# Experts layer: routing re-ordered into a pipeline over 16 groups, products in groups of 256 rows with a split contraction

## The chip, the cores and the metric

One core of one Trainium2 chip runs the whole program, one launch. The metric is device time in microseconds (us), the median of several executions. TensorE is PE in the profile, its weight loads PEld, VectorE DVE, ScalarE ACT, GpSimd POOL, SyncE SP; SP does nothing but load registers, wait and issue transfers here.

## The reference, cut to what matters

The model is a tower of two layers. The change touches only its last part, a mixture of experts over 8192 tokens (T) of 192 features (D), 8 experts of hidden width 768, each token going to its two best experts:

```python
h = h + _L1_ffn_ref(_layernorm(h, axis=-1), ln_gamma, ln_beta, router_w, w1, w2)

# _L1_ffn_ref, TOP_K = 2
residual = hidden_states
tokens = _layernorm(hidden_states, ln_gamma, ln_beta).reshape(T, D)
logits = tokens @ router_w                      # [8192, 8]
probs = softmax(logits)
topw, topi = jax.lax.top_k(probs, TOP_K)        # weights then divided by their sum
gates = zeros.at[arange(T)[:, None], topi].set(topw)
h = silu(einsum('td,edf->etf', tokens, w1))     # [8, T, 768]
y = einsum('etf,efd->etd', h, w2)
return residual + einsum('te,etd->td', gates, y)
```

All products are in fp32; TensorE takes an fp32 product in two passes, so the trace counts two matmul instructions for each one in the code. The kernel computes each token for its two experts alone.

## The kernel before, in words

`experts_stage` (L2236) runs four blocks one after the other; a block starts when every engine has ended the one before. Tokens are in tiles of 128 (P), 64 tiles in all, 4 tiles (TT) to a group of 512 (SEQ), 16 groups.

- `turned_norm` (L979, called with `twice=True`): for each group the outer layer norm, the residual sum into `H`, the second norm, eight transposes of a 128x96 piece on TensorE (L1108), two ScalarE copies that apply gamma and beta (L1124) into `xT`, and a store of the normalised rows to `x_rows` in DRAM.
- `route` (L2521): logits for all tokens, softmax, the two best, and the rank of each (token, expert) pair among those of its expert, for all 64 tiles in one run of 128x512 VectorE operations. The result is a slot number for each pair; each expert's slots are padded to whole groups of 512. GpSimd then scatters the row number of each pair to its slot (L2733: 128 indirect transfers, 128 rows of 4 bytes each), and SP reads the list back.
- `slot_products` (L2274): 40 groups of 512 slots, of one expert each. GpSimd gathers the group's rows (L2338, four indirect transfers) and later scatters its results to `y_rows` (L2350, four). TensorE turns the rows (L2381, 8 transposes), takes the first product (L2393: for each of six 128-wide pieces of the hidden layer two matmuls of K = 96, N = 512) and the second (L2404: 24 matmuls of N = 192). ScalarE takes the silu between them (L2430), VectorE scales the turned rows (L2446) and copies the result out of PSUM (L2454). TensorE's order in a turn for group g is first(g+1), turn_x(g+2), second(g).
- In the same block SP has, per turn, one `value_load` of the expert's number (L2306), the load of `w1` for group g+2 (L2309, 576 KB) behind a wait for first(g), and the load of `w2` for g+2 (L2312, 576 KB) behind a wait for second(g). SP issues in this order, so what stands behind a wait is issued after it.
- `combine_experts` (L2473) reads `y_rows` and adds the two results of each token with their gates.

Nothing but the code's order and its semaphores sets the order of the work; there is no planner.

## Time and profile before

| what | us |
| --- | --- |
| median of 3 runs (lowest to highest) | 5625.52 (5624.44 to 5627.29) |
| the profiled execution | 5627.54 |
| its span in the trace | 5625.7 |
| mean granted TensorE clock of the span, as a share of full speed | 0.894 |
| `turned_norm`, first ScalarE/TensorE/VectorE work to its last store | 113.2 |
| `route` | 244.5 |
| `slot_products`, block start to the start of combine | 796.5 |

The profiled execution was 1.9 us longer outside its span than inside (5627.54 against 5625.7), and 2.0 us above the median. The norm, the routing and the products stand in the last fifth of the span, from 4393.5 us (the experts' first transfer) to 5550.7 us (combine's first read); everything before and behind is the same code in both kernels. Times in the rows below are from the span's start. In a row of a timeline the first number is the start, the second how long the work took, and "x24" that it is 24 instructions of one kind; behind it, in brackets, the engine's idle time before and what ended it.

### The profile page before, as it was taken

Reading aid. Unit: us, or ns where it says so; the run is one execution under the profiler, and the core shown is the slowest. Engines: PE = TensorE matmul, PEld = TensorE weight load, DVE = VectorE, ACT = ScalarE, POOL = GpSimd, SP = SyncE. Lnnn points to the kernel's source line nnn. Section 1 sums busy time; section 2 is a strip of 40 time slices with the busy share of each in tenths; the row PEclk is TensorE's granted clock in tenths of the full one; section 3 lists DMA queues with packets and bytes.
Section 4 is the critical chain, followed back from the end, with each engine's and each line's share of the span. In section 5 each row is a group of like instructions: output and inputs, shape, how many; then the busy total and the mean of one; then the engine's idle time right before and its main releaser. Section 6 shows DMA issues by size and latency. Waiting matters only on the chain. (4 is left out here: it accounts for less than half of the span.)

```text
span 5625.7 us, 82593 instructions
## 1 busy us (share of the span) xinstructions
PE 4538.4 (81%) x24812; PEld 2586.4 (46%) x24812; DVE 2799.6 (50%) x4899; ACT 2290.5 (41%) x3727; POOL 1440.1 (26%) x1427
## 2 busy tenths in 40 slices
PE   4679999966999995878859779999998331999993
PEld 3323333422333333256636557777776200667672
DVE  4978888487888845334430234444444720111113
ACT  2536666253666643256622135444544100111110
POOL 6710000063000001022210033333332236344441
PEclk7879999987999997589969889999999565999996
DMA  6632222044222200001010000000000101333445
GB/s 89 182 95 77 76 79 64 0 142 128 77 79 79 76 8 5 1 2 45 22 31 0 0 8 1 2 1 1 1 1 1 39 11 29 99 101 101 109 98 158
DMA packets 374109, 298.06 MB, mean 53 GB/s; under 512 B 57997, under 2 KB 359488, under 8 KB 373952
## 3 DMA queue, kind: packets, MB, share of 16 engines
q1 hardware_dynamic: 342976, 251.73, 15.9%
q0 software_dynamic: 22528, 37.85, 3.4%
q10 hardware_dynamic: 8448, 6.29, 0.4%
q8 instruction: 110, 1.80, 0.1%
q14 instruction: 47, 0.39, 0.0%
HBM read 195.29 MB, written 99.26 MB: 52 GB/s over the span
## 5 line engine op out<-in xcount | busy, mean ns | idle before, releaser
L796 DVE TENSOR_REDUCE att_neg_max<-att_s_ps 128x1 f32<-128x512 f32 x1536 | 995.8, 686 | 196.7 <-PE att_s_ps L610 189.7
L738 ACT ACTIVATE att_probs<-att_st_ps 128x1024 f32<-128x1024 f32 x768 | 750.2, 1016 | 405.5 <-PE att_st_ps L673 405.4
L610 PE MATMUL att_s_ps<-main_H 96*128 96x512 bf16 x1536 | 556.6, 395 | 98.2 <-DVE att_neg_max L796 62.8
L673 PE MATMUL att_st_ps<-main_H 99*128 99x512 bf16 x1536 | 460.7, 382 | 12.9 <-DMA main_H<-att_max_rows 6.2
L2393 PE MATMUL slots_hid_ps<-slots_xT,slots_w 96*128 96x512 f32 x960 | 420.8, 595 | 0.0
L610 PEld LDWEIGHTS att_s_ps<-main_H 96*128 96x128 bf16 x1536 | 132.9, 97 | 610.7 <-DVE att_neg_max L796 509.3
L654 PE MATMUL att_o_ps<-att_probs,att_v_sb 128*32 128x512 f32 x3072 | 410.1, 606 | 1.4 <-ACT att_probs L738 1.4
L2157 POOL TENSOR_TENSOR sets_shifted<-sets_logits,sets_high 128x768 f32<-128x768 f32 x64 | 209.9, 3280 | 750.1 <-DVE sets_high L2213 750.1
L2430 ACT ACTIVATE slots_hid<-slots_hid_ps 128x512 f32<-128x512 f32 x240 | 143.3, 597 | 617.6 <-PE slots_hid_ps L2393 617.6
L771 POOL CAST att_max_parts<-att_neg_max 128x16 bf16<-128x16 f32 x96 | 18.8, 196 | 1215.9 <-DVE att_neg_max L796 1215.9
L2404 PE MATMUL slots_out_ps<-slots_w,slots_hid 128*128 128x192 f32 x1920 | 318.7, 326 | 1.3 <-DVE slots_y L2454 1.3
L2062 ACT ACTIVATE sets_outer_t<-sets_ring 128x512 f32<-128x512 f32 x384 | 222.4, 597 | 235.1 <-PE sets_ring L1951 235.1
L2404 PEld LDWEIGHTS slots_out_ps<-slots_w,slots_hid 128*128 128x128 f32 x1920 | 311.1, 190 | 2.0 <-issue 2.0
L2393 PEld LDWEIGHTS slots_hid_ps<-slots_xT,slots_w 96*128 96x128 f32 x960 | 182.2, 191 | 212.5 <-issue 212.5
L2446 DVE TENSOR_SCALAR slots_xT<-slots_turned_ps,experts_gamma_beta 96x512 f32<-96x512 f32 x80 | 61.0, 802 | 416.6 <-PE slots_turned_ps L2381 416.6
L913 PE MATMUL dense_out_ps<-dense_staged,tok_wf 128*128 128x512 f32 x576 | 251.4, 599 | 16.0 <-ACT dense_staged L900 16.0
L1951 PE MATMUL sets_ring<-main_idn,sets_outer 128*128 128x128 f32 x1536 | 234.5, 282 | 17.3 <-ACT sets_outer_t L2062 17.3
L473 PE MATMUL proj_v_ps<-tok_wv,proj_staged 128*128 128x384 f32 x256 | 127.1, 657 | 113.1 <-DVE proj_v_sb L507 113.1
L2350 POOL DMA_INDIRECT y_rows<-slots_y,slots_index_out x160 | 156.4, 978 | 206.4 <-DVE slots_y L2454 169.8
L1963 PE MATMUL sets_v_ps<-sets_outer_t,sets_wv 128*32 128x128 f32 x3072 | 203.6, 279 | 0.7 <-ACT sets_outer_t L2062 0.6
L1951 PEld LDWEIGHTS sets_ring<-main_idn,sets_outer 128*128 128x128 f32 x1536 | 167.7, 141 | 76.8 <-issue 38.1
L673 PEld LDWEIGHTS att_st_ps<-main_H 99*128 99x128 bf16 x1536 | 137.5, 98 | 120.7 <-ACT att_probs L738 32.6
(312 smaller groups left out, 7952.2 us busy)
## 6 DMA issues: line engine op xcount, KB each, us to landing
slots_w<-in_L_ffn_w_dram SPq DMA_DIRECT2D x80, 576.0 KB, 5.3
main_H<-q_parts SPq DMA_DIRECT2D x576, 64.0 KB, 2.2
main_H<-k_parts SPq DMA_DIRECT2D x576, 64.0 KB, 2.2
v_rows<-proj_v_sb SPq DMA_DIRECT2D x96, 256.0 KB, 3.1
att_v_sb<-v_rows SPq DMA_DIRECT2D x96, 256.0 KB, 2.9
q_parts<-main_H SPq DMA_DIRECT2D x96, 192.0 KB, 2.3
k_parts<-main_H SPq DMA_DIRECT2D x96, 192.0 KB, 2.6
combine_y<-y_rows SPq DMA_DIRECT2D x32, 384.0 KB, 4.5
```

The lines of the kernel that those rows point to most:

```text
L610: pe.matmul(s_ps[:, m % 2, :], q_sb[0:96, s, h, P * q:P * q + P], k_sb[0:96, s, h, :], start=True, stop=True).then_inc(s_done, 1)
L654: last = pe.matmul(o_ps[PAD * h:PAD * h + PAD, :], v_sb[:, s, t, PAD * h:PAD * h + PAD], probs[:, t % 2, h, :], start=(t == 0), stop=(t == ...
L673: last = pe.matmul(st_ps[:, h, :], k_sb[0:ROWS, s, h, P * t:P * t + P], q_sb[0:ROWS, s, h, :], start=True, stop=True)
L738: act.activation(probs[:, t % 2, 2 * half:2 * half + 2, :], st_ps[:, 2 * half:2 * half + 2, :], ACT.Exp, scale=SCALE).then_inc(exp_done, 1)
L796: dve.tensor_reduce(neg_max[:, s % 2, h, q:q + 1], s_ps[:, m % 2, :], AX.X, ALU.max, negate=True).then_inc(s_read, 1)
L913: last = pe.matmul(out_ps[:, half, m, :], wf[:, g, P * m:P * m + P], staged[:, half, g, :], start=(g == 0), stop=(g == NG - 1))
L1951: last = pe.transpose(bank(OT[k])[:, P * m:P * m + P], outer[:, q % 2, 2 * k + m // 2, P * (m % 2):P * (m % 2) + P], idn[:, :])
L1963: last = pe.matmul(v_ps[j:j + PAD, g, :], wv[:, m, :], outer_t[:, q % 2, 2 * h + m, :], start=(m == 0), stop=(m == 1))
L2062: act.activation(dst, src, ACT.Copy).then_inc(ring_copied, counted(number))
L2157: pool.tensor_tensor(shifted[:, :, :], logits[:, :, :], high[:, :].unsqueeze(2).to_broadcast([P, NH, SETS]), ALU.subtract).then_inc(shifte ...
L2393: last = pe.matmul(hid_ps[:, at, :], w1_sb[:, c, k, P * m:P * m + P], xT[:, c, k, :], start=(k == 0), stop=(k == 1))
L2404: last = pe.matmul(out_ps[:, k // 2, D * (k % 2):D * (k % 2) + D], hid[:, c, m, P * k:P * k + P], w2_sb[:, c, m, :], start=(m == 0), stop= ...
```

## The change

Before, norm and routing were two blocks and all slot numbers were known before the first row moved. Now one block, `dispatch` (L2268), runs a pipeline over the 16 groups of 512 tokens: norm of the group, transposes, logits, choice, rank (by a running count `seen`), slot numbers, and the scatter of the group's rows themselves, each to its slot in `x_slots`: 8 indirect transfers of 128 rows of 260 floats (192 features, features 128 to 191 once more, the row's number, padding). Each expert has a region of its own (`CAP` = 8448 rows). Behind the last group SP reads the 8 counts into registers and fills the rest of each expert's last group with empty rows (8 transfers, and 8 more for spare groups); a table says of each product group which expert it has and where it begins (`group_base`). The second norm's variance comes from the first's by five small GpSimd operations (`powers`).

`slot_products` (L2623) now has 72 groups of 256 rows. SP loads a group's rows by one plain transfer (L2672, 260 KB), where GpSimd gathered them. Features 0 to 127 are one matmul with K = 128; features 128 to 191, which each row has twice, lie on partitions 0 to 63 and 64 to 127 after the transposes, so that two matmuls of K = 64 for two pieces of the hidden layer stand on the two halves of the array and write to different PSUM banks. `combine_experts` is the same.

The core of the diff, with the lines of the code after as the profile will name them:

```diff
+def dispatch(...):                       # L2268; inner functions, a call for each group g
+            @block.sync                  # L2335
+                sp.wait_ge(table_set, 1)
+                for e in range(E):
+                    count = sp.value_load(counts_i[0:1, e:e + 1], min_val=0, max_val=TOKENS)
+                    sp.dma_start(x_slots[bass.ds(count + e * CAP, SLOT_ROWS), :]..., fill[:, e, :, :]).then_inc(filled, 16)
...
+            @block.gpsimd
+                pool.memset(rows[...], 0.0); pool.memset(fill[...], 0.0)     # 4160 and 8320 floats per partition
+                def scatter(g):
+                    half = g % 2
+                    pool.wait_ge(slots_ready, g + 1)
...
+                    for n in range(2):
+                        for k in range(TT):
+                            pool.indirect_dma_start(x_slots[:, :], bass.IndirectOffsetOnAxis(ap=slots[:, half, n, k:k + 1]...),
+                                                    rows[:, half, n, k, :], None).then_inc(scattered[half], 16)
+                powers(0)
+                powers(1)
+                for g in range(GROUPS):
+                    if g + 2 < GROUPS:
+                        powers(g + 2)
+                    scatter(g)
...
+            @block.tensor
+                turn(0)
+                score(0)
+                for g in range(GROUPS):
+                    if g + 1 < GROUPS:
+                        turn(g + 1)
+                        score(g + 1)
+                    rank(g)
...
+            @block.scalar
+                def scale_rows(g):
+                    half = g % 2
...
+                    if g >= 2:
+                        act.wait_ge(scattered[half], 16 * 2 * TT * (g // 2))
+                    for n in range(2):
+                        for k in range(TT):
+                            act.activation(rows[:, half, n, k, 0:D], once[:, half, k, :], ACT.Copy, scale=rstd2[:, half, k:k + 1])
...
+            @block.vector
+                def slot_numbers(g):
+                    dve.wait_ge(ranked, g + 1)
+                    step(dve.tensor_tensor(place[:, :, :], ranks..., regions, ALU.add))
+                    for n in range(2):
+                        step(dve.tensor_tensor(equal[:, :, :], masks[n][:, :, :], place[:, :, :], ALU.mult))
+                        step(dve.tensor_reduce(slots_f[:, n, :], equal[:, :, :], AX.X, ALU.add))
...
+                    dve.tensor_copy(slots[:, half, :, :], slots_f[:, :, :]).then_inc(slots_ready, 1)
...
+                for g in range(GROUPS):
+                    shift(g)
+                    if g + 2 < GROUPS:
+                        statistics(g + 2)
+                    if g + 1 < GROUPS:
+                        normalise(g + 1)
+                    choose(g)
+                    slot_numbers(g)
...
 def slot_products(...):
                 def turn(g, c):                                     # SP
-                    e = expert(g + 2)
+                    e, base = expert(g + 2), base_of(g + 2)
+                    sp.wait_ge(turned_done, g + 1)
+                    sp.wait_ge(out_indexed, g + 1)
+                    load_rows(base, c)
                     sp.wait_ge(hid_done, g * M + M)
                     load_first(e, c)
                     sp.wait_ge(out_done, g + 1)
                     load_second(e, c)
...
-                    for m in range(M):                              # PE, first
-                        for k in range(2):
-                            last = pe.matmul(hid_ps[:, at, :], w1_sb[:, c, k, P * m:P * m + P], xT[:, c, k, :], ...)
+                    for p in range(PASSES):
+                        banks = hid_banks(j, p)
...
+                        for odd in range(2):
+                            m = 2 * p + odd
+                            pe.matmul(banks[:, odd, :], w1_sb[:, c, P * m:P * m + P], xT[:, c, 0, :], start=True, stop=False)
+                        for odd in range(2):
+                            rows = slice(REST * odd, REST * odd + REST)
+                            pe.matmul(banks[:, odd, :], w1_rest[rows, c, p, :], xT[rows, c, 1, :], start=False, stop=True)
...
```

In `dispatch` TensorE has no counterpart before. Its order around two groups is this; the names are the tile written and the tiles read: L2413 is `turn` of the next group, L2423 its `score`, L2433 and L2434 `rank` of the group itself.

```order
L2413 MATMUL disp_turned<-main_idn,disp_rows 96x128 x8
L2423 MATMUL disp_logits<-disp_router,disp_xT 128x8 x8
L2433 MATMUL disp_ranks<-disp_both,disp_known 128x32
L2434 MATMUL disp_ranks<-disp_seen,disp_known 128x32
L2413 MATMUL disp_turned<-main_idn,disp_rows 96x128 x8
```

So the rank of a group, from which its slot numbers come, stands behind the transposes and the logits of the next group. ScalarE's order around two groups in the same block is this; L2482 is the exponential of a group, L2462 the scaling of the next group's rows (twice four), L2477 the copies of the turned rows with gamma and beta, L2469 the doubling of the last features.

```order
L2482 ACTIVATE disp_exps<-disp_left 128x32
L2462 ACTIVATE disp_rows<-disp_once,disp_rstd 128x192 x8
L2477 ACTIVATE disp_xT<-disp_turned,experts_gamma_beta 96x512 x2
L2469 ACTIVATE disp_rows<-disp_rows 128x4x64 x2
L2482 ACTIVATE disp_exps<-disp_left 128x32
```

The exponential of a group stands ahead of the scaling, and the scaling ahead of everything of the next group. In the loop of the products this is SP's turn before, with the semaphores that it waits for:

```order
L2306 TENSOR_LOAD experts_group_expert
L2306 ISA x2
L2317 ISA
L2309 ISA [waits slots_hid_done]
L2309 DMA slots_w<-in_L_ffn_w_dram 96x2x768
L2312 DMA slots_w<-in_L_ffn_w_dram 128x6x192 [waits slots_out_done]
```

And this is SP's order after, from one load of `w2` to the next load of `w1`; the reads of the expert's number and of the group's base, and the load of the rows, stand between them:

```order
L2682 DMA slots_w<-in_L_ffn_w_dram 128x6x192 [waits slots_out_done]
L2666 ISA
L2666 TENSOR_LOAD experts_group_expert
L2666 ISA x2
L2669 REGISTER_ALU
L2669 TENSOR_LOAD experts_group_base
L2669 ISA x2
L2672 ISA [waits slots_out_indexed,slots_turned_done]
L2672 DMA slots_x<-x_slots 128x520
L2690 ISA
L2676 ISA [waits slots_hid_done]
L2676 DMA slots_w<-in_L_ffn_w_dram 128x768
```

So the rows of group g+2 and then its `w1` (this load and two smaller ones, L2679) are issued behind the load of `w2` that waits for second(g-1). TensorE's order in the loop of the products before, from the last piece of the first product to the second product:

```order
L2393 MATMUL slots_hid_ps<-slots_xT,slots_w 128x512 x2
L2378 ISA
L2381 MATMUL slots_turned_ps<-main_idn,slots_x 96x128 x8
L2399 REGISTER_ALU
L2404 MATMUL slots_out_ps<-slots_w,slots_hid 128x192 x24
```

And after, from the last two pieces on (L2768 is K = 128, L2771 the two halves with K = 64):

```order
L2768 MATMUL slots_hid_ps<-slots_xT,slots_w 128x256 x2
L2771 MATMUL slots_hid_ps<-slots_xT,slots_w_rest 128x256 x2
L2750 ISA
L2752 ISA
L2755 MATMUL slots_turned_ps<-main_idn,slots_x 128x128 x4
L2774 ISA
L2775 ISA
L2777 REGISTER_ALU
L2780 MATMUL slots_out_ps<-slots_w,slots_hid 128x192 x12
```

The transposes of the rows of g+2 still stand between the first product of g+1 and the second of g, with half the work on either side of them; full and half-height matmuls alternate three times in a group.

## Rows read from the trace of the kernel before

**Rows 1.** Stretches: busy us (instructions) of each engine, granted clock, DMA share, GB/s.

```profile
2300.00:2400.00 100.00, 100.00 (x107) 22.26 (x108) 20.09 (x27) 17.45 (x26) 0.00 (x0) 0.50 0.00 0
4396.50:4509.70 113.20, 31.00 (x128) 23.15 (x128) 103.03 (x432) 23.05 (x32) 33.46 (x33) 0.50 0.16 56
4509.70:4754.20 244.50, 41.76 (x134) 11.38 (x134) 30.22 (x78) 10.02 (x17) 122.68 (x128) 0.58 0.03 4
4754.20:5550.70 796.50, 763.79 (x3200) 529.14 (x3200) 101.88 (x160) 144.58 (x241) 325.37 (x400) 0.98 0.38 99
4771.50:5532.90 761.40, 760.12 (x3185) 526.03 (x3184) 99.33 (x156) 143.30 (x240) 311.37 (x383) 1.00 0.38 99
```

**Rows 2.** Groups of L2733: count, busy us, mean ns, idle before, releasers.

```profile
L2733 POOL DMA_INDIRECT slot_rows<-route_known,route_slots x128 | 122.7, 958 | 117.5 <-DVE route_slots L2709 72.2 <-issue 45.2
```

**Rows 3.** Timeline where the scatter of row numbers starts.

```profile
4575.73 0.20 DVE L2709 CAST route_slots<-route_slots_f 128x64 int32<-128x64 f32 x1
...
4576.82 1.10 POOL L2733 DMA_INDIRECT slot_rows<-route_known,route_slots  x1 [72.24 <-DVE route_slots L2709]
```

**Rows 4.** Timeline of TensorE, one turn of the products.

```profile
4803.09 10.46 PE L2393 MATMUL slots_hid_ps<-slots_xT,slots_w 96*128 96x512 f32 x24
4813.39 1.04 PE L2381 MATMUL slots_turned_ps<-main_idn,slots_x 128*96 128x128 f32 x8
4814.27 7.97 PE L2404 MATMUL slots_out_ps<-slots_w,slots_hid 128*128 128x192 f32 x48
4822.07 1.45 PE L2393 MATMUL slots_hid_ps<-slots_xT,slots_w 96*128 96x512 f32 x3
```

**Rows 5.** SP's waits in the products: us, times, longest.

```profile
SPq L2312 <- PE slots_out_ps L2404: 650.2, 38, 18.4
```

**Rows 6.** Timeline of GpSimd where the products start.

```profile
4743.75 0.96 POOL L2733 DMA_INDIRECT slot_rows<-route_known,route_slots  x1 [0.30 <-issue]
4754.24 0.19 POOL L2334 COPY slots_index<-experts_tokens 128x4 int32<-128x4 int32 x1 [9.53 <-POOLq L2577]
```

**Rows 7.** DMA issues of the whole span: count, KB each, median us to landing.

```profile
att_v_sb<-v_rows SPq DMA_DIRECT2D x96, 256.0 KB, 2.9
...
y_rows<-slots_y,slots_index_out POOLq DMA_INDIRECT x160, 3.4
slot_rows<-route_known,route_slots POOLq DMA_INDIRECT x128, 4.7
```

**Rows 8.** Operations of the old norm: count, busy us, mean ns, idle before.

```profile
L1089 POOL TENSOR_TENSOR moe_norm_rstd<-moe_norm_var,moe_norm_power 128x4 f32<-128x4 f32 x32 | 33.4, 1042 | 74.6 <-DVE moe_norm_var L1048 74.6
```

**Rows 9.** ScalarE's copies of L2071: ns min/median/max.

```profile
L2071 ACT ACTIVATE sets_v<-sets_logits_ps x64: 322/324/325, 3260.9 to 4299.3; 128x192 f32<-128x192 f32 x64
```

**Rows 10.** Timeline of TensorE, a group's transposes in the old norm.

```profile
4410.65 1.94 PE L1108 MATMUL moe_norm_turned<-main_idn,moe_norm_rows 128*96 128x128 f32 x8 [17.82 <-DVE moe_norm_rows L1051]
```

**Rows 11.** Timeline of ScalarE behind them.

```profile
4412.73 1.44 ACT L1124 ACTIVATE moe_xT<-moe_norm_turned,experts_gamma_beta 96x512 f32 x2 [21.60 <-PE moe_norm_turned L1108]
```

**Rows 12.** Timeline of TensorE in the stage ahead, matmuls of few columns.

```profile
4370.44 2.77 PE L2035 MATMUL sets_out_ps<-sets_v_diag,sets_probs_t 128*128 128x34 f32 x12 [0.64 <-ACT sets_probs_t L2062]
```

**Rows 13.** GpSimd's memset of L1848: ns min/median/max.

```profile
L1848 POOL MEMSET sets_qk<- x1: 5222/5222/5222, 3240.1 to 3240.1; 128x6144 f32 x1
```

**Rows 14.** SP's queue around a second product's end.

```profile
4803.28 0.39 SPq L2312 DMA_DIRECT2D slots_w<-in_L_ffn_w_dram  x1
4804.61 0.32 SPq L2309 DMA_DIRECT2D slots_w<-in_L_ffn_w_dram  x1
```

**Rows 15.** Transfers of L2312 to landing.

```profile
DMA to landing us min/median/max: 4.1/4.5/10.2
```

**Rows 16.** Timeline of TensorE, full and 32-column tiles in turn.

```profile
3800.43 0.63 PE L1963 MATMUL sets_v_ps<-sets_outer_t,sets_wv 128*32 128x128 f32 x8
3800.99 0.66 PE L1951 MATMUL sets_ring<-main_idn,sets_outer 128*128 128x128 f32 x4
3801.57 0.41 PE L1963 MATMUL sets_v_ps<-sets_outer_t,sets_wv 128*32 128x128 f32 x4
```

More of the change, by code:

```diff
@@ L2359, in _, with four @@
-                gather(0, 0)
-                gather(1, 1)
-                later_gather(2, 0, 1)
-                later_gather(3, 1, 1)
-                with pool.Fori(2, PAIRS) as it:
-                    for c in range(2):
-                        later_gather(it * 2 + c, c, it)
-                        scatter(it * 2 + (c - 4), c, it - 2)
-                for pair in (PAIRS - 2, PAIRS - 1):
-                    for c in range(2):
-                        scatter(pair * 2 + c, c, pair)
+                def four(it, first, last):
+                    for j in range(4):
+                        c = j % 2
+                        if not (last and j >= 2):
+                            pair = it * 2 + (j // 2 + 1)
+                            if not (first and j < 2):
+                                pool.wait_ge(stored[c], pair * (16 * SK) - 16 * SK)
+                            numbers(it * 4 + (j + 2), c, (j + 2) % 4, pair)
+                        scatter(it * 4 + j, c, j)
@@ L2398, in second @@
+                def second(g, c, pair, start=False):
                     pe.wait_ge(w2_in[c], pair * 16 + 16)
-                    pe.wait_ge(func_done, g * M + M)
-                    if not (isinstance(g, int) and g == 0):
-                        pe.wait_ge(out_copied, g * 2)
-                    for k in range(TT):
+                    pe.wait_ge(func_done, g * PASSES + PASSES)
+                    if not start:
+                        pe.wait_ge(out_copied, g - 1)
+                    for k in range(SK):
@@ L2411, in _, with four @@
[L2411 to L2420 removed]
+                def four(it, start, last):
+                    for j in range(4):
+                        g = it * 4 + j
+                        c = j % 2
+                        if not (last and j == 3):
+                            first(g + 1, (j + 1) % 4, it * 2 + (j + 1) // 2)
+                        if not (last and j >= 2):
+                            turn_x(g + 2, c, it * 2 + (j // 2 + 1))
+                        second(g, c, it * 2 + j // 2, start and j < 2)
@@ L2422, in _, with function @@
+                turn_x(0, 0, 0, True)
+                turn_x(1, 1, 0)
+                first(0, 0, 0, True)
+                four(0, True, False)
+                with pe.Fori(1, TURNS - 1) as it:
+                    four(it, False, False)
+                four(TURNS - 1, False, True)
             @block.scalar
             def _(act):
-                def function(g, c):
-                    if not (isinstance(g, int) and g < 2):
+                def function(g, j, start):
+                    c = j % 2
+                    if not (start and j < 2):
@@ L2438, in _, with scale @@
+                for j in range(4):
+                    function(j, j, True)
+                with act.Fori(1, TURNS) as it:
+                    for j in range(4):
+                        function(it * 4 + j, j, False)
             @block.vector
             def _(dve):
-                def scale(g, c):
+                def scale(g, c, start=False):
                     dve.wait_ge(turned_done, g + 1)
-                    if not (isinstance(g, int) and g < 2):
+                    if not start:
```

666 lines of the change are left out of this document (368 added, 298 removed).

## The prediction

> **What bounds the kernel now.** I read the stretches first, because the share of the whole span says nothing of the three stages that change. In the old norm VectorE is busy 103.03 of 113.2 us; TensorE runs at half clock there (0.50, that is 1.2 GHz). In the routing no engine is: GpSimd is busy 122.68 of 244.5 us [rows 1], all of it in 128 scatters that cannot start until the slot numbers of all tokens stand. The reader should see GpSimd's 72.2 us of waiting for VectorE's slot numbers, and then 45.2 us between the scatters, so (122.7 + 45.2) / 128 = 1.31 us for each [rows 2]. In the products TensorE is busy 760.12 of 761.40 us at full clock (1.00, 2.4 GHz) [rows 1]: it is the bound. One turn of it lasts 4822.07 - 4803.09 = 18.98 us, of which the first product takes 10.30 (24 passes of .429), eight transposes .88 (.11 each) and the second product 7.80 (48 passes of .1625) [rows 4]. SP waits 650.2 us in 38 waits for the second product [rows 5]; so transfers now wait for TensorE, and TensorE for no transfer. From the first transfer of the stage (4393.5) to the products' block is 360.7 us, and the products' block takes 796.5. Those are the two sums to replace; combine has no edit.
>
> **Dispatch: the loop.** Overlapping norm, routing and scatter could save most of 360.7 us if the slowest engine set the pace. Per group VectorE would need some 6.4 us for the norm (103.03 / 16, more than it now does, since the second norm's statistics go) [rows 1] and about 35 small operations at .20 [rows 3], 14 us in all; GpSimd 8 x 1.31 = 10.5 for the scatters [rows 2], two powers of 1.04 [rows 8] and three smaller operations, 14 us. But the orders of TensorE and ScalarE close a loop. The rank of group g stands behind the logits of g+1; those need the rows of g+1; ScalarE may only write them when the scatter of g-1 has landed, as `rows` has two halves; and that scatter needs the slot numbers of g-1. So from slot numbers to slot numbers there is one serial chain:
> - hand-over to GpSimd, cast's end to first scatter: 4576.82 - 4575.93 = .9 [rows 3];
> - seven further scatters to issue, 7 x 1.31 = 9.2 [rows 2], and the last one's landing. 128 rows of 768 bytes land in 3.4, rows of 4 bytes in 4.7, a plain load of 256 KB in 2.9 [rows 7]; rows of 1040 bytes are nearest to the first, 3.4 (2.9 to 4.7);
> - four scalings of 128x192. The trace has .32 without a scale per partition [rows 9] and .72 for 512 columns with scale and bias per partition (half of the pair) [rows 11]; near the first, .42, so 1.7; then eight transposes at half clock, 1.94 [rows 10], with the hand-over 3.7 together. The other four scalings run beside them;
> - two copies, 1.5 [rows 11];
> - eight matmuls for logits and two for ranks, 20 passes of few columns. Twelve such passes take 2.77, .23 each [rows 12]: 4.6;
> - six small VectorE operations for the slot numbers at .20 [rows 3] with their own waits: 1.4.
>
> Sum .9 + 9.2 + 3.4 + 3.7 + 1.5 + 4.6 + 1.4 = 24.7 us. With the bounds of the landing and .1 more or less at each hand-over it is 22.5 to 26.5. The rest of VectorE's group work (14 us) lies beside the scatter and its landing (13.5); if it did not fit, it would add what is over. There are 14 such turns (groups 1 to 14): 346 us.
>
> Ahead of them: GpSimd's memsets of 4160 and 8320 floats per partition at 5222 ns / 6144 = .85 ns [rows 13] are 10.6 us, and `powers` stand behind them, 2 x 1.04 [rows 8] plus three small ones, 3.0. Then rows, transposes, copies and 16 passes of group 0 (3.7 + 1.5 + 3.7 = 8.9), softmax's first step and the exponential (3), the same 8.9 for group 1, which stands ahead of rank(0), and rank and slot numbers, 2.3, with hand-overs 1.3: 38 us. Behind them: the scatters of groups 14 and 15, .9 + 15 x 1.31 = 20.6 to the last issue; then the landing alone (3.4) or what lay between the last scatter and the products before, 10.5 [rows 6]. Counts and fills run beside the scatter. I take the middle, 27 (24 to 31).
>
> Dispatch: 38 + 346 + 27 = 411 against 360.7, **+50 us**, with 375 to 445 as its ends.
>
> **Products: TensorE's part.** 72 groups of 256 are 18432 rows against 20480. A pass of 256 columns is half of .429 [rows 4], .215; K = 128 or 96 makes no difference in columns. First product: 12 passes of K = 128, 2.6; 12 passes of K = 64, which are 1.3 if the two halves of the array run at once and 2.6 if not; transposes .44; second product 24 x .1625 = 3.9. No row has matmuls on halves. The nearest is a stage with 32-column tiles: eight passes on column tiles take 3800.99 - 3800.43 = .56, four full ones .58 [rows 16], where .11 a pass [rows 4] would be .44 for four full ones and .88 for eight in line. So tiles do run two at once, and going there and back costs (.56 - .44) + (.58 - .44) = .26. Three such trips in a group make the first product 2.6 + 1.3 + .8 = 4.7 (3.9 without them; 6.0 if the halves don't pair), and TensorE's turn 4.7 + .44 + 3.9 = 9.1 (8.3; 10.3). Trips alone are 72 x .8 = 58 us of TensorE's time. The page "TensorEngine Tiling (Array Packing)" of the Trainium skill, section "Key Properties", says that a change of the tiling mode drains TensorE, which speaks against the change; the .26 agrees, and without such a drain TensorE's turn would be 8.3. In my forecast neither sets the pace, because of the next part.
>
> **Products: the rows come late.** SP issues in order: `w2` for g+1 behind second(g-1), two `value_load`s, the rows of g+2. TensorE wants these right behind first(g+1). Count from the end of second(g-1): `w2` leaves at .19 (4803.28 - 4803.09) [rows 4, 14]; with one `value_load` the next load left 1.33 later [rows 14]. The second costs between 0 and .94 (1.33 less the .39 of the issue); I take .5. So the rows leave at 2.0. Their 260 KB land 2.9 later as 256 KB do [rows 7], at 4.9, if `w2` does not disturb them; if they stand behind all of it, `w2` lands at .19 + 4.5 = 4.7 [rows 15] and 260 KB more take 1.3 (by (4.5 - 2.9) us for 320 KB more), 6.0. `w2` is issued 1.8 us ahead and is not done by then, so I am nearer to the upper, 5.9. TensorE is ready at 4.7 and waits. Turn: 5.9 + .1 + .44 + 3.9, with hand-over **10.4 us**. `w1` of g+2, issued behind the rows, has until 10.4; by the same rate it lands at about 9.
>
> Products: 4.7 for first(0), 70 turns of 10.4, two turns without rows 12.6, and what stands outside the turns. Before this was 796.5 - 40 x 18.98 = 37.3; four gathers of 1.3 us ahead of the first group become one load, 32. Sum 4.7 + 728 + 12.6 + 32 = 777, **-19 us**.
>
> Together +31: 5627.5 + 31 = 5658.6 for an execution like the profiled one, which lies 2 us above the median: **5656**.
>
> **Rivals.** A measurement of this kernel can tell about 0.2%, 11 us, from no change.
> - *The forecast*, 0.50, own range 5615 to 5700 (both stages' bounds). Where the halves don't pair, so that half of the edit does not do what it says, TensorE's turn is 10.3 and the time the same: that is inside it.
> - *The rows land in time*, 0.20, on the faster side. For it: 2.9 us for 256 KB is a median of a stage with other traffic; the products' queues are busy only .38 of the time [rows 1]. Against: `w2` is just then in the same queues. It decides when rows land before 5.3 after second's end and the halves pair. At 4.9 the turn is 9.4, 70 us less, 5586; at 4.7 TensorE is the bound, 9.1, 91 us less, 5565. The page "DMA: Bandwidth & Descriptors" of the Trainium skill, section "Anatomy of one DMA — SWDGE (gpsimd) path", fits 2.0 us plus bytes / 436e3, which gives 260 KB an estimate of 2.6 us and this case fully; the row of 2.9 is for SP's own loads and decides.
> - *The loop is not closed*, 0.05: if scaling does not wait long (a landing that is nearly free, scatters that go faster), GpSimd's 14 us set the pace: 14 x 10.5 = 147 less, 5510. Against it speak the two orders.
> - *Rows later still*, 0.20: behind all of `w2` and then with their own 2.9, 4.7 + 2.9 = 7.6, turn 12.1, 119 us more, 5775; half way 5715. For it: `w2` landed up to 10.2 late [rows 15].
> - *TensorE's clock falls*, 0.05: it was at 0.50 through 100 us in which its smaller tiles kept it busy 100.00 of 100.00 [rows 1], so being busy alone does not hold it. Passes at 1.2 GHz take about twice as long; the turn would be over 17, and the time above 6000.
>
> **Numbers.** The likeliest is 5656. 5560 to 5745 leaves out the unclosed loop, the clock, and the last third of the late rows, under 2 in 10. Faster by over 0.2%: the rows in time, the open loop and the lowest part of the forecast, 0.31; within it 0.11; slower 0.58.
>
> **What would show it.** Dispatch: ScalarE's scaling (L2462) waits for the scatter's landing in each turn of about 24.7 us, GpSimd idle 10 or more between two groups; the block is about 411 us long. Products: TensorE's transposes (L2755) wait for `slots_x` some 1.2 us in each turn of 10.4, at clock 1.00. I am wrong if these waits go to another engine, if the halves cost more than 6 us in the first product, or if the turn is under 9.5.

## The result and the profile after

The change makes the kernel slower: 5676.63 us median (5673.15 to 5680.11, 4 runs) against 5626.12 (5624.44 to 5627.29, 4 runs), a ratio of 1.009 with a 95% interval of 1.0074 to 1.0106. The profiled execution has a span of 5678.3 us, 52.6 more than before.

Where these 52.6 us lie follows from three points in time: the stage's first transfer in SP's queue (4398.5 after, 4393.5 before), the first work of the products (4792.9, a transfer of SP; before 4754.2, a copy on GpSimd [rows 6], 1.0 us ahead of SP's first transfer there) and combine's first read (5603.7, 5550.7). Norm and routing take 394.4 us in place of 360.7, **+33.7**; the products 810.8 in place of 796.5, **+14.3**; combine -.4. The other 5.0 lie ahead of the stage, in code that is the same; the stage's start moves as much from run to run (4393.8 and 4401.7 in two runs of one kernel, below).

These are stretches of the changed kernel, with the columns of [rows 1]: the new routing block, the products, and two parts of the products.

```profile
4398.50:4792.90 394.40, 103.43 (x450) 93.36 (x450) 162.26 (x788) 82.48 (x208) 187.69 (x211) 0.50 0.15 56
4792.90:5603.70 810.80, 697.56 (x3744) 536.96 (x3744) 111.75 (x216) 130.26 (x217) 151.99 (x216) 0.97 0.50 146
5110.00:5260.00 150.00, 127.00 (x637) 100.48 (x638) 19.62 (x38) 21.50 (x36) 25.50 (x37) 0.92 0.46 133
5400.00:5500.00 100.00, 89.94 (x498) 69.31 (x497) 14.92 (x29) 16.41 (x28) 19.46 (x28) 1.00 0.51 148
```

In the routing block no engine is busy half of the time: something goes round in a loop. In the products TensorE has 697.56 us of work, where it had 763.79 in this stretch before, yet the stretch is longer. So the edit did cut TensorE's busy time by 66 us, and waits took that and 14 us more.

**One turn of the routing**, first ScalarE's timeline of the changed kernel:

```profile
4448.59 2.87 ACT L2462 ACTIVATE disp_rows<-disp_once,disp_rstd 128x192 f32<-128x192 f32 x8 [12.65 <-DMA x_slots<-disp_rows,disp_slots]
4452.11 1.44 ACT L2477 ACTIVATE disp_xT<-disp_turned,experts_gamma_beta 96x512 f32<-96x512 f32 x2 [0.65 <-PE disp_turned L2413]
...
4472.57 2.88 ACT L2462 ACTIVATE disp_rows<-disp_once,disp_rstd 128x192 f32<-128x192 f32 x8 [12.58 <-DMA x_slots<-disp_rows,disp_slots]
```

Then TensorE's, between the two:

```profile
4450.13 1.94 PE L2413 MATMUL disp_turned<-main_idn,disp_rows 128*96 128x128 f32 x8 [16.10 <-ACT disp_rows L2462]
4453.60 3.58 PE L2423 MATMUL disp_logits<-disp_router,disp_xT 96*128 96x8 f32 x16 [1.53 <-ACT disp_xT L2477]
4457.04 0.61 PE L2433 MATMUL disp_ranks<-disp_both,disp_known 128*128 128x32 f32 x2
```

And GpSimd's, with the last scatter of one group, the first of its powers, and the first scatter of the next group:

```profile
4445.69 0.96 POOL L2391 DMA_INDIRECT x_slots<-disp_rows,disp_slots  x1 [0.30 <-issue]
4446.66 1.05 POOL L2372 TENSOR_TENSOR disp_rstd<-disp_var,disp_power 128x4 f32<-128x4 f32 x1
...
4460.19 1.10 POOL L2391 DMA_INDIRECT x_slots<-disp_rows,disp_slots  x1 [10.47 <-DVE disp_slots L2582]
```

The reader can walk the loop: last scatter issued (4445.69), landed, scaling starts (4448.59), transposes (4450.13), copies (4452.11), logits (4453.60), ranks (4457.04), slot numbers, next scatter (4460.19), where GpSimd had waited 10.47 us. ScalarE's scaling starts 4472.57 - 4448.59 = 23.98 us after the one before; the median from one group's first scatter to the next group's is 23.9. In 10 of the 14 turns the profile names a small operation of GpSimd's `powers` as what ended ScalarE's wait. That operation is of a later group and had not to be waited for. The times settle it: in 13 of the 14 turns the scaling starts .16 us behind the landing of the last scatter of two groups earlier, and once .44 behind it.

**One turn of the products**, TensorE's timeline of the changed kernel:

```profile
5103.88 1.03 PE L2768 MATMUL slots_hid_ps<-slots_xT,slots_w 128*128 128x256 f32 x4
5104.84 0.70 PE L2771 MATMUL slots_hid_ps<-slots_xT,slots_w_rest 64*128 64x256 f32 x4
5105.47 1.13 PE L2768 MATMUL slots_hid_ps<-slots_xT,slots_w 128*128 128x256 f32 x4
...
5109.95 0.66 PE L2755 MATMUL slots_turned_ps<-main_idn,slots_x 128*128 128x128 f32 x4 [1.03 <-DMA slots_x<-x_slots]
5110.45 4.07 PE L2780 MATMUL slots_out_ps<-slots_w,slots_hid 128*128 128x192 f32 x24
5114.35 1.03 PE L2768 MATMUL slots_hid_ps<-slots_xT,slots_w 128*128 128x256 f32 x4
```

SP's queue in the same turn, and the times of all loads of the rows (L2672) to landing:

```profile
5104.07 0.39 SPq L2682 DMA_DIRECT2D slots_w<-in_L_ffn_w_dram  x1
5106.03 0.33 SPq L2672 DMA_DIRECT2D slots_x<-x_slots  x1
```

```profile
DMA to landing us min/median/max: 2.7/3.9/5.7
```

The turn is 5114.35 - 5103.88 = 10.47 (median of all turns 10.75). The first product ends at 5.04 into it; the rows were issued at 2.15 (at 2.5 in every other turn) and the transposes start at 6.07, after 1.03 us of waiting. TensorE's waits over the whole stage, each with us in all, times, and the longest:

```profile
PE disp_turned L2413 <- ACT disp_rows L2462: 243.8, 16, 16.4
PE slots_turned_ps L2755 <- DMA slots_x<-x_slots: 120.7, 71, 23.0
```

Before, TensorE waited for no transfer inside the turns; now it does in nearly each. And it pays for it once more: between 5110 and 5260 the granted clock falls to 0.92 on average. A second product there:

```profile
5145.62 5.75 PE L2780 MATMUL slots_out_ps<-slots_w,slots_hid 128*128 128x192 f32 x24
```

It took 5.75 us, where the same 24 passes took 4.07 above: some of its passes take .32 us in place of .16, which is the lower clock of 1.2 GHz, right behind a wait of 2.11 us for rows. Ten turns between 5097 and 5270 have such a stretch. They were 12 to 13.7 us long, and each began behind a wait of 1.5 to 2.9 us for rows, where the median wait of the stage is 1.3. They make the mean turn 10.96.

### The profile page after: what moved, and what is told of

Its sections match the earlier page's. It is cut to its first block and busy times, and to the rows that moved or that the text cites. A ratio compares the mean times of both kernels' runs of the same rounds, so it can differ in the third digit from the quotient of the medians.

```text
span 5678.3 us, 85476 instructions
## 1 busy us (share of the span) xinstructions
PE 4506.8 (79%) x25544; PEld 2655.2 (47%) x25544; DVE 2839.0 (50%) x5233; ACT 2325.6 (41%) x3862; POOL 1298.7 (23%) x1293
## 3 DMA queue, kind: packets, MB, share of 16 engines
q10 hardware_dynamic: 8448, 6.29, 0.4%
## 5 line engine op out<-in xcount | busy, mean ns | idle before, releaser
L673 PE MATMUL att_st_ps<-main_H 99*128 99x512 bf16 x1536 | 460.9, 383 | 13.7 <-DMA main_H<-att_max_rows 6.2
L2811 ACT ACTIVATE slots_hid<-slots_hid_ps 128x512 f32<-128x512 f32 x216 | 129.0, 597 | 665.1 <-PE slots_hid_ps L2771 665.1
L2827 DVE TENSOR_SCALAR slots_xT<-slots_turned_ps,slots_affine 128x256 f32<-128x256 f32 x144 | 71.6, 539 | 476.1 <-PE slots_turned_ps L2755 476.1
L2780 PE MATMUL slots_out_ps<-slots_w,slots_hid 128*128 128x192 f32 x1728 | 306.6, 336 | 0.0
L2780 PEld LDWEIGHTS slots_out_ps<-slots_w,slots_hid 128*128 128x128 f32 x1728 | 293.2, 198 | 0.3 <-issue 0.3
L2724 POOL DMA_INDIRECT y_rows<-slots_y,slots_index_out x144 | 138.5, 962 | 460.1 <-DVE slots_y L2834 427.8
L2768 PE MATMUL slots_hid_ps<-slots_xT,slots_w 128*128 128x256 f32 x864 | 238.4, 399 | 0.0
L2413 PE MATMUL disp_turned<-main_idn,disp_rows 128*96 128x128 f32 x128 | 31.0, 424 | 243.8 <-ACT disp_rows L2462 243.8
```

The lines of the kernel that those rows point to most:

```text
L673: last = pe.matmul(st_ps[:, h, :], k_sb[0:ROWS, s, h, P * t:P * t + P], q_sb[0:ROWS, s, h, :], start=True, stop=True)
L2768: pe.matmul(banks[:, odd, :], w1_sb[:, c, P * m:P * m + P], xT[:, c, 0, :], start=True, stop=False)
L2780: last = pe.matmul(out_ps[:, c, D * k:D * k + D], hid[:, c, m, P * k:P * k + P], w2_sb[:, c, m, :], start=(m == 0), stop=(m == M - 1))
```

## The experiments

Each kernel ran beside the kernel before on the same chip, and its ratio is to the time of that one there (5628 to 5631 us; the change's own 5626). The stages' lengths are taken as above, from the same three points. The last column has the median turn of a group in us, in the routing and in the products.

| kernel | median us | ratio (95%) | routing | products | turns: routing, products |
| --- | --- | --- | --- | --- | --- |
| before | 5626.12 | 1 | 360.7 | 796.5 | -, 18.98 for 512 rows |
| the change | 5676.63 | 1.009 (1.0074 to 1.0106) | 394.4 | 810.8 | 23.9, 10.75 |
| rows ahead | 5573.40 | 0.990 (0.9883 to 0.9916) | 395.1 | 700.4 | 23.9, 9.37 |
| values first | 5608.90 | 0.9961 (0.9946 to 0.9977) | 395.5 | 736.1 | 23.9, 9.84 |
| three buffers | 5537.84 | 0.9833 (0.9817 to 0.985) | 257.9 | 803.6 | 14.1, 10.78 |
| rank first | 5578.80 | 0.9905 (0.9883 to 0.9926) | 291.8 | 816.3 | 16.5, 10.76 |
| both | 5430.25 | 0.9648 (0.9632 to 0.9664) | 258.1 | 700.7 | 14.1, 9.37 |
| both again | 5432.10 | 0.965 (0.9637 to 0.9663) | 258.0 | 700.4 | 14.1, 9.37 |
| both, 96 and 96 | 5438.64 | 0.9662 (0.9649 to 0.9675) | 257.8 | 708.5 | 14.1, 9.52 |
| both, one half | 5537.51 | 0.9838 (0.9824 to 0.9851) | 257.9 | 801.8 | 14.1, 10.65 |
| one trip | 5390.52 | 0.9571 (0.9558 to 0.9584) | 257.9 | 657.0 | 14.1, 8.58 |
| one power | 5402.98 | 0.9593 (0.958 to 0.9606) | 267.9 | 658.5 | 14.8, 8.59 |
| power and order | 5365.02 | 0.9536 (0.9523 to 0.955) | 236.2 | 655.2 | 12.5, 8.58 |
| order only | 5382.35 | 0.9562 (0.9549 to 0.9575) | 248.1 | 658.6 | 13.5, 8.62 |

**Rows ahead.** The core of the edit, in SP's turn:

```diff
-                    e, base = expert(g + 2), base_of(g + 2)
-                    sp.wait_ge(turned_done, g + 1)
-                    sp.wait_ge(out_indexed, g + 1)
-                    load_rows(base, c)
+                    e = expert(g + 2)
+                    rows_of(g + 3, 1 - c)     # waits turned_done, out_indexed >= g + 2, then load_rows
                     sp.wait_ge(hid_done, g * M + M)
```

> Edit: SyncE loads the rows of a product group one turn earlier (rows of g+3 where it loaded those of g+2); nothing else. Theory (the rows come late): the wait of the transposes for the rows, 120.7 us over 71 transposes after the change, goes; the turn falls from about 10.7 us (11.0 on average with the stretch of lower clock) to TensorE's own 5.04 + .49 + 3.9 = 9.4, the clock stays at 1.00 through the products, and the kernel gains 70 x 1.3 to 1.6 = 90 to 110 us: 5567 to 5587 against 5676.6. Rival (the halves of the array or the transfers' bandwidth set the pace): the turn stays at 10.4 or more, with the time at 5660 or above, and TensorE's wait moves to the weights (w1 or w2) or its passes grow longer.

It came out as the theory said: 5573.4, the turn 9.37. Its products, and the stretch of them without their start and end:

```profile
4794.30:5494.70 700.40, 678.89 (x3744) 521.74 (x3744) 111.78 (x216) 130.27 (x217) 152.94 (x216) 0.98 0.58 169
4815.00:5480.00 665.00, 664.43 (x3678) 510.47 (x3678) 108.68 (x210) 127.82 (x214) 148.54 (x209) 1.00 0.59 172
```

TensorE is busy 664.43 of 665.00 us at full clock, with the same transfers at a higher rate (172 GB/s, against 148 in the change's stretch from 5400 on). So neither the halves nor the bandwidth held the change back; when the rows left did.

**Values first.** SP's turn, with the reads of registers moved ahead of the wait:

```diff
+                    e, base = expert(g + 2), base_of(g + 2)
+                    before = expert(g + 1)
+                    sp.wait_ge(out_done, g)
+                    load_second(before, 1 - c)
                     sp.wait_ge(turned_done, g + 1)
                     sp.wait_ge(out_indexed, g + 1)
                     load_rows(base, c)
                     sp.wait_ge(hid_done, g * M + M)
                     load_first(e, c)
-                    sp.wait_ge(out_done, g + 1)
-                    load_second(e, c)
```

> Edit: SyncE reads the expert's number and the base of the group ahead of its wait for the second product, in place of behind it, so that the load of the rows is issued right behind that of w2; the rows are not loaded a turn earlier. Theory (each us of SyncE's work behind the wait delays the rows): they leave about .8 us after the second product's end, where they left 2.15 to 2.5 after it, land about 3.9 later, at 4.7 to 5.1, and TensorE is ready for them at 5.0; turn 9.4 to 9.8, gain of 70 to 105 us, 5572 to 5607. Rival (the rows stand behind w2 in the queues, so that an earlier issue lands no earlier): landing grows to 5 or more, turn 10.5 or more, 5660 or above.

SP's queue in one turn and the landing of the rows:

```profile
5307.23 0.39 SPq L2682 DMA_DIRECT2D slots_w<-in_L_ffn_w_dram  x1
5307.87 0.34 SPq L2672 DMA_DIRECT2D slots_x<-x_slots  x1
```

```profile
DMA to landing us min/median/max: 2.7/4.3/4.9
```

The rows leave .64 us behind `w2`, where they left 1.95 or 2.3 behind it in turn, but their landing grows from 3.9 to 4.3; TensorE's wait for them falls from 120.7 to 61.5 us and the turn to 9.84. At 5608.9 this is just outside of what I expected. Theory and rival are both true in part: of the 1.3 us by which the rows leave earlier in the turn on average, .9 come back in the turn and .4 go to a longer landing, closer behind `w2`.

**Three buffers.** `rows` and `slots` have three buffers, three semaphores for the scatters:

```diff
-                    if g >= 2:
-                        act.wait_ge(scattered[half], 16 * 2 * TT * (g // 2))
+                    if g >= 3:
+                        act.wait_ge(scattered[g % 3], 16 * 2 * TT * (g // 3))
```

> Edit: the tile of scaled rows in the routing block has three buffers in place of two (slot numbers too), so that scaling the rows of g+1 waits for the scatter of g-2, not of g-1; nothing else. Theory (the loop is closed by the landing of the scatter of g-1): the turn of 23.8 us falls to GpSimd's own 10.1 for the scatters, 3.3 for the powers and a hand-over, 13.5 to 15; 14 turns give 125 to 145 us: 5532 to 5552. Rival (VectorE's serial chain or the order of TensorE and ScalarE binds next): the turn falls to 17 to 20 only, 5585 to 5625. Rival (the landing is not what scaling waits for): no change.

GpSimd from the first scatter of a group to that of the next:

```profile
4542.65 1.10 POOL L2391 DMA_INDIRECT x_slots<-disp_rows,disp_slots  x1 [0.41 <-POOL disp_rstd L2380]
...
4553.28 1.05 POOL L2372 TENSOR_TENSOR disp_rstd<-disp_var,disp_power 128x4 f32<-128x4 f32 x1
...
4556.74 1.10 POOL L2391 DMA_INDIRECT x_slots<-disp_rows,disp_slots  x1 [0.41 <-POOL disp_rstd L2380]
```

The turn is 4556.74 - 4542.65 = 14.09, GpSimd no longer waits for slot numbers, and the block falls from 394.4 to 257.9 us; time and turn lie in the range of the theory. The landing of the scatter of g-1 closed the loop.

**Rank first.** Two buffers, TensorE's order alone:

```diff
                 for g in range(GROUPS):
+                    rank(g)
                     if g + 1 < GROUPS:
                         turn(g + 1)
                         score(g + 1)
-                    rank(g)
```

> Edit: TensorE takes the rank of group g ahead of the transposes and logits of g+1, in place of behind them; two buffers as in the change. Theory (the loop needs both the two buffers and this order): the slot numbers of g no longer wait for the landing of g-1, but logits of g+1 (about 7 us from the turn on) and VectorE's choice (about 11 us) now stand one behind the other; turn 18 to 20, 14 turns give 50 to 80 us: 5597 to 5627. Rival (the landing alone sets the turn): 23.8 as before, 5677. Rival (putting the choice in line costs as much as the landing): slower than 5677.

The turn fell further than I thought, to 16.5, and the time below the range. One row of TensorE's waits in the stage shows what took the place of the landing, VectorE's choice:

```profile
PE disp_ranks L2433 <- DVE disp_seen L2562: 133.0, 16, 8.8
```

That is 8.3 us a group, not the 11 that I had put in line. VectorE's timeline in one turn, from the first operation behind the logits to the last that the ranks need:

```profile
4538.83 0.19 DVE L2539 TENSOR_REDUCE disp_high<-disp_logits 128x4 f32<-128x32 f32 x1 [5.56 <-PE disp_logits L2423]
...
4539.16 1.13 DVE L2507 BATCH_NORM_STATS2 disp_stats<-main_H 128x6 f32<-128x192 f32 x4
...
4542.17 0.96 DVE L2525 TENSOR_TENSOR main_H<-main_H,disp_once 128x768 f32<-128x768 f32 x1
...
4547.22 0.17 DVE L2562 TENSOR_TENSOR disp_seen<-disp_seen,disp_both 128x8 f32<-128x8 f32 x1
```

All of VectorE's group work up to the ranks stands in this line, the statistics and the normalisation of other groups with it (from 4539.16 to 4543.13, 4.0 us), and it takes 4547.39 - 4538.83 = 8.6 us. Each of the two things, order and buffers, was needed for the 23.9.

**Both**, run twice.

> Edit: the rows of the products one turn earlier and three buffers in the routing, together. Theory: the two gains are in different stages and add: 90 to 110 and 125 to 145 us, 5422 to 5462, faster than the kernel before by 3 to 3.6 per cent. Rival: what one gives is lost in the other, 5500 or above.

> The version with both edits again, unchanged, beside the two others of this call on the same chip. All theories: 5422 to 5440.

They took 5430 and 5432 us: the gains (103 and 139 us against the change) add.

**Both, 96 and 96.** The contraction as before the change, in groups of 256:

```diff
-                        for odd in range(2):
-                            pe.matmul(banks[:, odd, :], w1_sb[:, c, P * m:P * m + P], xT[:, c, 0, :], start=True, stop=False)
-                        for odd in range(2):
-                            pe.matmul(banks[:, odd, :], w1_rest[rows, c, p, :], xT[rows, c, 1, :], start=False, stop=True)
+                            for k in range(2):
+                                last = pe.matmul(banks[:, odd, :], w1_sb[:, c, k, P * m:P * m + P], xT[:, c, k, :], ...)
```

> Edit: on top of the two earlier edits together (rows one turn earlier, three buffers), the contraction is again 96 and 96 rows in place of 128 rows and two halves of 64. Theory (the drains at each change between full and half height eat most of what the halves save): 24 passes of .215 are 5.16 us where the split first product took 4.9 to 5.04; turn 9.5 to 9.65 against 9.37 to 9.39, 8 to 18 us slower than the version with both edits, 5438 to 5448. Rival (the split saves its full quarter of the first product, 6 passes of .215): 1.3 us a turn, 93 us slower, 5520. Rival (the split costs more than it saves): faster than the version with both edits.

TensorE's first product in one turn:

```profile
5002.86 5.35 PE L2769 MATMUL slots_hid_ps<-slots_xT,slots_w 96*128 96x256 f32 x24
5008.05 0.60 PE L2755 MATMUL slots_turned_ps<-main_idn,slots_x 128*96 128x128 f32 x4
```

5.19 us for 24 passes against about 5.0 for the split one: the turn is .15 longer, the products 8 us, the whole kernel some 6.5 (the intervals of the two ratios overlap). As the change does it, the split is worth next to nothing.

**Both, one half.** All K = 64 matmuls on the lower half of the array:

```diff
-                            rows = slice(REST * odd, REST * odd + REST)
-                            pe.matmul(banks[:, odd, :], w1_rest[rows, c, p, :], xT[rows, c, 1, :], start=False, stop=True)
+                            pe.matmul(banks[:, odd, :], w1_rest[:, c, 2 * p + odd, :], xT[0:REST, c, 1, :], start=False, stop=True)
```

> Edit: on top of the two earlier edits together, all matmuls with K = 64 use the lower half of the array (partitions 0 to 63), none the upper half; the two weights' loads for the halves become one. Theory (two halves run at once): the six pairs of passes fall apart, 6 x .215 = 1.3 us more in each first product; turn 10.6 to 10.7, 87 to 95 us slower than with both edits, 5515 to 5530. Rival (they do not run at once, and the .63 us for four passes is due to something else): no slower than 5440.

The first two rows of a first product:

```profile
5001.71 1.03 PE L2773 MATMUL slots_hid_ps<-slots_xT,slots_w 128*128 128x256 f32 x4
5002.66 1.13 PE L2775 MATMUL slots_hid_ps<-slots_xT,slots_w_rest 64*128 64x256 f32 x4
```

Four half-height passes on one half take 5003.72 - 5002.66 = 1.06 us, on both halves .63 (5105.47 - 5104.84 above). So the halves do run at once, and without it the kernel is 105 us slower, more than the 87 to 95 expected. The turn accounts for 71 x 1.28 = 91 of them. Some 12 more stand in the first full turn, which TensorE spent wholly at a granted clock of 0.50 (24.8 us), where it took 12.9 at 0.80 with both edits.

**One trip.** All full-height matmuls first, then all half-height ones, with six PSUM banks:

```diff
                     for p in range(PASSES):
                         banks = hid_banks(j, p)
                         for odd in range(2):
                             m = 2 * p + odd
                             pe.matmul(banks[:, odd, :], w1_sb[...], xT[:, c, 0, :], start=True, stop=False)
+                    for p in range(PASSES):
+                        banks = hid_banks(j, p)
                         for odd in range(2):
```

> Edit: on top of both earlier edits, the first product takes all six full-height pieces first and then all six half-height ones, so that full and half height alternate once in a group, not three times. For that the hidden pieces have six PSUM banks and the second product's result one in place of two. Theory (each round trip between full and half height costs TensorE (5.0 - 18 x .215) / 3 = .38 us): two trips less are .75 us a turn, turn 8.6, 72 x .75 = 54 us faster than the version with both edits, 5370 to 5385. Rival (the time above the columns is not from the change of height): turn 9.37 and 5432 as before. Rival (the transfers cannot follow a shorter turn, or the single bank of the result makes TensorE wait): turn between, with a wait for weights, rows or VectorE in TensorE's row.

TensorE's first product in one turn:

```profile
5007.81 1.57 PE L2778 MATMUL slots_hid_ps<-slots_xT,slots_w_rest 64*128 64x256 f32 x12
5009.31 0.66 PE L2760 MATMUL slots_turned_ps<-main_idn,slots_x 128*128 128x128 f32 x4
```

Twelve half-height passes take 1.50 us, .125 each in place of .158. The turn falls by .79 to 8.58, the kernel by 42 us to 5390.5. The changes of height cost what was expected. The time is 5 us above the range: 15 turns wait for the weights, 6.8 us in all, and others are longer without a wait that the profile names (median 8.58, mean 8.78).

**One power.** One power over eight values on GpSimd, three small operations more on VectorE:

```diff
+                    step(dve.reciprocal(var[:, half, 1, :], var[:, half, 0, :]))
+                    step(dve.tensor_tensor(var[:, half, 1, :], var[:, half, 1, :], mean_var[:, half, :, 1], ALU.mult))
+                    dve.tensor_scalar(var[:, half, 1, :], var[:, half, 1, :], EPS, None, ALU.add).then_inc(var_done, 1)
...
+                    pool.tensor_tensor(rstd[:, half, :, :], var[:, half, :, :], power[:, :, :], ALU.pow).then_inc(rstd_done, 1)
```

> Edit: on top of the version with one trip, GpSimd's five operations for the two norms of a routing group are one power over eight values, and three small VectorE operations find its second argument. Theory (with three buffers GpSimd sets the routing's turn: 10.6 for eight scatters and 3.45 for the powers make the 14.1 seen): the powers cost 1.0 to 2.1, the turn falls to 12 to 13, 15 to 30 us faster than the version with one trip, about 5350 to 5365. Rival (VectorE's serial chain, about 12 us a group, becomes the bound or is it already): no gain, or slower by the .6 us a group that it takes over.

My theory fell. GpSimd's power and its next scatter:

```profile
4541.19 1.67 POOL L2369 TENSOR_TENSOR disp_rstd<-disp_var,disp_power 128x8 f32<-128x8 f32 x1
4545.41 1.04 POOL L2379 DMA_INDIRECT x_slots<-disp_rows,disp_slots  x1 [2.55 <-DVE disp_slots L2573]
```

GpSimd has less work and now waits 2.55 us for the slot numbers; the turn grew from 14.1 to 14.8, by what VectorE took over. So with three buffers a second loop, over VectorE's statistics and normalisation, was as long as GpSimd's work.

**Power and order, order only.** VectorE's statistics move behind the choice, with and without the one power:

```diff
-                    if g + 2 < GROUPS:
-                        statistics(g + 2)
                     if g + 1 < GROUPS:
                         normalise(g + 1)
                     choose(g)
+                    if g + 2 < GROUPS:
+                        statistics(g + 2)
                     slot_numbers(g)
```

> Edit: on top of the version with one trip and one power, VectorE takes the statistics of group g+2 behind the choice of group g, where it waits 3.6 us for TensorE's ranks, in place of ahead of the normalisation of g+1. Theory (with three buffers two things of nearly the same length set the routing's turn: GpSimd's 14.05 us, and a loop from slot numbers over VectorE's statistics and normalisation, ScalarE's scaling, TensorE's logits and ranks back to slot numbers, 14.1, which became 14.8 when VectorE took over the three operations): the loop falls by 2.4 us to about 12.4, GpSimd's part is 10.6 + 1.67 + .4 = 12.7; turn 12.6 to 12.9, 15 to 22 us faster than the version with one trip (5390.5) and 28 to 32 faster than with one power (5403): 5368 to 5376. Rival (GpSimd alone set the turn and the late slot numbers have another cause): 14.1 or more, 5390 or above.

> Edit: on top of the version with one trip only VectorE's order, with GpSimd's five operations for the norms as they were. Theory (GpSimd's 10.6 + 3.45 are then left as the bound): turn 14.1 to 14.5, the same time as the version with one trip, 5388 to 5396. Rival (the loop over VectorE alone set the turn): turn 12.7, 5370.

GpSimd with power and order, a power, the next scatter, and the next power:

```profile
4542.05 1.67 POOL L2369 TENSOR_TENSOR disp_rstd<-disp_var,disp_power 128x8 f32<-128x8 f32 x1
4543.92 1.12 POOL L2379 DMA_INDIRECT x_slots<-disp_rows,disp_slots  x1 [0.20 <-issue]
...
4554.57 1.67 POOL L2369 TENSOR_TENSOR disp_rstd<-disp_var,disp_power 128x8 f32<-128x8 f32 x1
```

Now GpSimd is the bound, 12.52 us a turn without a wait for another engine, and the kernel at 5365.0 is the fastest of all, 3 us below the range that I gave. So the second loop is shown: GpSimd's shorter work paid only when VectorE's statistics had left the line. The order alone gave more than I expected (5382 us and a turn of 13.5, not 14.1): in 13 of the 16 groups of one trip one scatter took 1.58 us, and here it took .96 in all but two. What stretches it is open.

## Why the prediction was right, and where it was off

The direction, the place and the mechanism of both waits were right; the time was 20.6 us more than the forecast (5676.6 against 5656), inside the forecast's own range of 5615 to 5700. That it came so near is luck in part: routing was put some 16 us too high and the products 34 too low, and the 5 us by which the stage began later in the profiled execution are in no term.

- *Dispatch, +50 forecast, +33.7 measured.* The chain was the right one; three buffers and rank first, each of which opens it at another place, show that it was closed. The turn was 23.9, not 24.7: from the first scatter to the scaling 12.3 (9.2 + 3.4 forecast), from there to the next scatter 11.6 (12.1 forecast). A scatter of 1040-byte rows landed in 2.6 median, below the 2.9 that I had as the lower bound. Ahead of the loop it took 36.8 (38), behind it 23.7 (27). The low end that the prediction gives for the turn, 22.5, does not follow from its terms, which give 24.7 - .5 - .7 = 23.5; that changes nothing here.
- *Products, -19 forecast, +14.3 measured.* This is the term that was mis-sized, with the wrong sign. The mechanism stood: rows issued at 2.15 to 2.5 (2.0), landed 3.9 later, at 6.1 to 6.4 (5.9), turn 10.75 median (10.4): 70 x .35 = 25 us. The mean turn was 10.96, 71 x .21 = 15 us more, and that is the clock, which the sum left at 1.00: TensorE's 3744 instructions were busy for 697.56 us here and for 678.89 with the rows ahead. These two make 40 us, where the stage was 34 above the forecast (810.8 against 777); what lies outside the turns was some 6 less.
- *TensorE's own turn*, 9.1 forecast, was 9.37. A trip between the heights cost (5.04 - 18 x .215) / 3 = .39, not .26, the size from column tiles [rows 16]. The page "TensorEngine Tiling (Array Packing)" of the Trainium skill, section "Key Properties", has a drain at each change of the mode; the trace agrees, and the turn of one trip, .79 us shorter for two trips less, shows the cost by itself.
- *The rival of rows in time* did not come: 260 KB took 3.9 us to land. Nor did *rows later still*: they landed at 6.1 to 6.4, near the forecast's 5.9 and not at 7.6. The page "DMA: Bandwidth & Descriptors", section "Anatomy of one DMA — SWDGE (gpsimd) path", of the Trainium skill gives an estimate of 2.6 us by its fit, which is for transfers issued from GpSimd. No median of these loads of SP is near it (3.8 with the rows ahead, 4.3 closer behind `w2`), so the measurement decides.
- *The clock's rival*, put at 0.05 and at above 6000 us, came in a mild form: some turns, not all. That the waits cause it was not shown by itself. With the rows ahead the waits and the low clock are both gone from the turns, and with the values first, where no wait in the turns was over 1 us, the low clock is gone too. The same waits as in the change went with ten such turns in rank first and with four in three buffers (mean turn .07 above the median). Each of these 14 turns began behind a wait of 1.9 to 2.3 us, but some turns behind waits as long ran at full clock.
- *The unclosed loop* gave, once opened, 136.5 us in the block (147 put down for it).

## What to carry to other kernels

When a pipeline has two buffers, follow one item from the write of a buffer to the landing that frees it, through every engine's order: if that path holds two items' worth of serial work, one more buffer can be worth more than a faster operation (here 139 us for a third buffer, where GpSimd's shorter power alone gained nothing). When a load is taken from an engine that had time and given to an ordered queue, look at what it stands behind; here loading rows one turn earlier gave 103 us. A gain in an engine's work shows only after its waits are gone: with the waits gone the split contraction was worth about 6.5 us as written, hardly clear of the noise, and 48 with one change of height a group.

## What was not expected of the hardware

- Twelve passes on halves of the array cost .125 us each when they follow one another, .158 in runs of four, full-height ones .215. So the halves run side by side, but each trip between the heights costs about .39 us for going and coming back.
- Indirect scatters of 1040-byte rows landed in 2.6 us median, with the queues .15 busy, faster than those of 768 bytes in the products before (3.4) or of 4 bytes (4.7) [rows 7].
- GpSimd's power over 128x8 took 1.67 us, over 128x4 1.04.
- TensorE's granted clock fell to 0.92 on average over 150 us in which its rows show 127.00 of 150.00 us busy, and was 1.00 in a stretch at 89.94 of 100.00. The ten turns at the lower clock each began behind a wait of 1.5 to 2.9 us.
